# An LSTM decoder on one core: the activated f, and the triples of zeros, i and g, move from SBUF to PSUM

## The edit

The activated f (`forget`) and the triples of zeros, i and g (`cell_by`) no longer lie in SBUF. `forget` shares a PSUM bank with the cell, `cell_by` has a bank to itself. ScalarE writes both and VectorE reads both. The f activation also waits until VectorE has halved the cell of the step before, as both touch the same bank.

```diff
-        self.forget = sb("forget", [P, B])
-        self.cell_by = sb("cell_by", [P, B, 3])
         self.cell_add = sb("cell_add", [P, B, 3])
...
-        self.cell = ctx.enter_context(nc.psum_tensor("cell" + tag, [P, BANK], F32))[:, 0:3 * B]\
-                       .rearrange("p (b k) -> p b k", k=3)
+        state = ctx.enter_context(nc.psum_tensor("state" + tag, [P, BANK], F32))
+        gates = ctx.enter_context(nc.psum_tensor("gates" + tag, [P, BANK], F32))
+        self.cell = state[:, 0:3 * B].rearrange("p (b k) -> p b k", k=3)
+        self.forget = state[:, 4 * B:5 * B]
+        self.cell_by = gates[:, 0:3 * B].rearrange("p (b k) -> p b k", k=3)
...
     def act_step(self, act, t, k):
         act.wait_ge(self.f_ready, t + 1)
+        act.wait_ge(self.half_done, t + 1)
         act.activation(self.forget[:, :], self.z_of(self.z_f, k, B), ACT.Tanh, scale=1.0 / Z_SCALE)\
            .then_inc(self.f_done, 1)
```

## What the kernel has to compute

```python
def step(carry, xw):
    h, c = carry
    z = xw + h @ U
    i, f, g, o = jnp.split(z, 4, axis=-1)
    i = jax.nn.sigmoid(i)
    f = jax.nn.sigmoid(f)
    g = jnp.tanh(g)
    o = jax.nn.sigmoid(o)
    c = f * c + i * g
    h = o * jnp.tanh(c)
    return ((h, c), h)
...
dec = _lstm(rep @ Wd + bd, Ud, return_sequences=True)
```

## Where the time went without the edit

| what | value |
|---|---|
| median time of three runs | 4758.23 us |
| profiled execution, its own time / span of its trace | 4766.31 us / 4764.6 us |
| busy PE / VectorE / ScalarE, share of the span | 64% / 58% / 37% |
| f activations of the decoder (L598): count, first and last start | 1101, 2330.4 and 3988.1 us |
| from one f activation to the next, (3988.1 - 2330.4) / 1100 | 1.507 us |
| scan that makes the cell, SBUF to PSUM, 128x12 (L621) | 192 ns |
| scan that makes the low part, SBUF to SBUF, 128x12 (L647) | 183 ns |
| halving of the cell in one step of the timeline (L633) | starts at 3000.62 us, 0.14 us long |

### Its profile

The page is one execution under the profiler, slowest core; times in us unless marked ns, Lnnn a source line. Parts: engine busy times, 40 slices in busy tenths (PEclk is TensorE's granted clock), DMA queues, the critical chain, the costliest instruction groups (busy, mean ns, idle before and its releaser), DMA issues. The chain is left out here.

```text
span 4764.6 us, 184492 instructions
## 1 busy us (share of the span) xinstructions
PE 3029.1 (64%) x66334; PEld 2474.0 (52%) x66335; DVE 2761.3 (58%) x21839; ACT 1772.7 (37%) x11295; POOL 310.5 (7%) x662
## 2 busy tenths in 40 slices
PE   7958888888888888888644444444444445257286
PEld 3347777777777777777533333333333334156232
DVE  1266666666666666666655555555555554511297
ACT  1044444444444444444433333333333332011043
POOL 5000000000000000000000000000000000243400
PEclk8755555555555555555555555555555555555576
DMA  2010000000000000000200000000000000022000
GB/s 66 0 78 4 5 4 4 4 4 4 4 4 4 4 4 4 4 4 4 39 0 0 0 0 0 0 0 0 0 0 0 0 0 2 10 66 62 15 0 11
DMA packets 78611, 50.02 MB, mean 10 GB/s; under 512 B 64928, under 2 KB 72160, under 8 KB 76896
## 3 DMA queue, kind: packets, MB, share of 16 engines
q1 hardware_dynamic: 55361, 31.38, 2.5%
q10 hardware_dynamic: 17952, 4.46, 0.4%
q0 software_dynamic: 4608, 4.73, 0.4%
HBM read 23.60 MB, written 16.95 MB: 9 GB/s over the span
## 5 line engine op out<-in xcount | busy, mean ns | idle before, releaser
L579 PE MATMUL z_f_dec<-out_sub_dec,U 128*128 128x4 f16 x3303 | 265.4, 173 | 932.3 <-DVE out_sub_dec L638 932.3
L579 PEld LDWEIGHTS z_f_dec<-out_sub_dec,U 128*128 128x128 bf16 (+1 forms) x3303 | 174.2, 109 | 1033.9 <-DVE out_sub_dec L638 1033.9
L460 PE MATMUL z_ifg_fwd<-h_hi_fwd,U 128*128 128x4 f16 x9909 | 445.7, 168 | 306.9 <-issue 206.3
L460 PEld LDWEIGHTS z_ifg_fwd<-h_hi_fwd,U 128*128 128x128 bf16 (+1 forms) x9909 | 353.0, 106 | 388.0 <-issue 211.5
L598 ACT ACTIVATE forget_dec<-z_f_dec 128x4 f32<-128x4 f32 x1101 | 191.5, 174 | 771.6 <-PE z_f_dec L579 771.6
L460 PE MATMUL z_ifg_bwd<-h_hi_bwd,U 128*128 128x4 f16 x9909 | 441.1, 168 | 57.5 <-DVE h_hi_bwd L511 8.1
L614 DVE SCALAR_TENSOR_TENSOR cell_add_dec<-forget_dec,c_half_dec 128x4 f32<-128x4 f32 x1101 | 181.9, 165 | 470.7 <-ACT forget_dec L598 470.7
L460 PEld LDWEIGHTS z_ifg_bwd<-h_hi_bwd,U 128*128 128x128 bf16 (+1 forms) x9909 | 351.1, 106 | 140.7 <-DVE h_hi_bwd L511 112.6
L486 ACT ACTIVATE tanh_c_bwd<-gates_bwd 128x4 f32<-128x4 f32 x1101 | 225.8, 205 | 404.7 <-DVE gates_bwd L498 404.7
L486 ACT ACTIVATE tanh_c_fwd<-gates_fwd 128x4 f32<-128x4 f32 x1101 | 226.1, 205 | 399.6 <-DVE gates_fwd L498 399.6
L579 PE MATMUL z_ig_dec<-out_sub_dec,U 128*128 128x4 f16 x6606 | 362.1, 166 | 0.0
(11 more groups left out here) (359 smaller groups left out, 10307.0 us busy)
## 6 DMA issues: line engine op xcount, KB each, us to landing
raw<-slots SPq DMA_DIRECT2D x68, 128.0 KB, 2.3
slots<-zeros SPq DMA_DIRECT2D x8, 1024.0 KB, 9.8
answers<-res ACTq DMA_DIRECT2D x34, 128.0 KB, 2.1
gamma<-in_L_tok_d_gamma_batched SPq DMA_DIRECT2D x8, 512.0 KB, 8.0
expert_w<-in_L_ffn_W SPq DMA_DIRECT2D x1, 2048.0 KB
slots<-XN,slot POOLq DMA_INDIRECT x72, 2.1
got<-answers,slot POOLq DMA_INDIRECT x72, 2.4
out_h<-R SPq DMA_DIRECT2D x4, 256.0 KB
```

What stands on the lines that cost most here:

```text
L460: return pe.matmul(out, U[part][:, g * H:(g + 1) * H], h[:, :], start=False, stop=last, skip_group_check=True)
L579: return pe.matmul(out, U[part][:, g * H:(g + 1) * H], h, start=False, stop=last, skip_group_check=True)
```

## Forecast, written ahead of the run

A chain of short, latency-bound instructions was taken to bound each of the decoder's 1101 serial steps. About 15 ns less a step gave 17 us less in all: 4741 us, range 4715 to 4770 us.

## Measured

The edit hardly moved the run time (-0.42%).

The changed kernel takes 4740.04 us, the median of seven runs (4736.62 to 4752.52), against 4760.84 us for the kernel before in seven runs. By the medians it is 20.8 us, or 0.4%, faster. The ratio is 0.9958, with a 95% interval of 0.9945 to 0.9971.

What follows compares the result with a forecast made beforehand.

Steps and rivals of the forecast that it cites:

- a chain of short instructions: Decoder's 1101 serial steps, 1.507 us each: latency-bound instructions, not engine throughput, bound a step; f activation and product are on the path.
- in slack: The i and g activation in each decoder step ends 0.14 us before the scan, so its write has slack.
- half of the 32 ns: ScalarE's write of f to PSUM: estimated about 15 ns quicker a step, from reads of 205 against 173 ns.
- no penalty for VectorE in reading PSUM: Product and scan reading PSUM: no added time, as the cell's halving takes 143 ns against 159 ns from SBUF.
- a slower kernel, 4778 us: Decoder: ScalarE's write gains nothing, product and scan add 18 ns a step; chance of slower by over 0.2%: 0.18.
- the added wait free: ScalarE's wait before f for the previous step's halving: long met, as that ends 0.23 us before the activation.

## Looking back

### Why the prediction was right

**The main cause.** Nearly all of the gain comes from one instruction: ScalarE's tanh of f takes 158 ns when it writes PSUM and 174 ns when it writes SBUF. VectorE sits idle for that result in every one of the 1101 dependent steps, so the 16 ns come off every step. With f alone moved, and the wait that goes with it, the kernel took 4743.55 us against 4761.44 (estimated ratio 0.9959, where the whole change gave 0.9958), and the decoder's stretch shrank by 19.3 us, where the whole change took off 19.9. The wait is not what brings this: with the wait added and nothing moved the kernel took 4764.57 us.

**What bounds the step.** The prediction took a step as a chain of short instructions. In it stand f's activation, then VectorE's product (1 + f) * c/2, then the scan that makes the new cell, while the activation of i and g ends early, in slack. That holds: with the triples of zeros, i and g alone moved, the i and g activation became 19 ns shorter, from 181 to 162 ns, and the decoder took 1657.5 us instead of 1657.7. Shortening an activation that ended 0.14 us before its reader started brought next to nothing.

**The size.** No row showed ScalarE writing PSUM, so the prediction took half of the 32 ns by which ScalarE reads PSUM faster than SBUF: 15 ns a step, 17 us in all. The activation gave 16 ns, and the step 18 ns, 20.8 us by the times. The estimate priced the write alone. The product became 1 ns shorter with f in PSUM. The scan became 1 ns shorter too, but it did so as well with the triples alone moved, when the decoder gained only 0.2 us; where the rest of the 18 ns comes from the runs do not show. Half of the read's advantage was a guess, and only its outcome supports it. That 4741 us was forecast and 4740.04 measured is in part luck too: the gain was some 4 us larger than forecast, and the kernel before came out 2.6 us slower (4760.84 us in seven runs, against 4758.23 in the three that the forecast started from). The Trainium skill says, in "ScalarE: Activation LUTs", section "Step-by-step: what each stage is for", that PSUM is the lower-latency destination of an ACTIVATE. The trace agrees, 158 against 174 ns.

**VectorE's reads.** The prediction saw no penalty for VectorE in reading PSUM, from a halving of the cell out of PSUM that took 143 ns beside a two-operation instruction out of SBUF at 159 ns. That comparison mixed the operand's place with the number of operations, but what it was used for holds: the product takes 164 ns with f in PSUM and 165 with f in SBUF, and the scan 191 ns with the triples in PSUM against 192. The prediction also allowed for a slower kernel, 4778 us, at 9 ns more for each PSUM operand that VectorE reads, though its range ended at 4770. The 9 ns were the difference between two scans of which one writes PSUM (192 ns) and the other SBUF (183 ns). They differ in more than that, and no run shows what makes it; for reads the direct comparison shows no such price. The Trainium skill gives VectorE an access overhead of about 60 ns on SBUF and about 125 ns on PSUM ("Perfetto Trace Analysis", Optimizing Scalar/DVE Operations). By those figures the product could have grown by about 65 ns, an estimate from the two. The trace does not agree for these small instructions: the product became 1 ns shorter.

**The wait.** The prediction called the added wait free, as the halving of the cell that it waits for is done 0.23 us before f starts (0.22 us in the trace after). With the wait alone added, the kernel took 4764.57 against 4761.44 us, an estimated ratio of 1.0005 with an interval of 0.9996 to 1.0014. The decoder took 2.0 us more in the one profiled execution of each, about 1.6 ns in every step and one more long step. So it is cheap, but the runs do not show that it costs nothing at all.

### What to carry to other kernels

In a chain of dependent steps with few elements each, place a tile by the engine whose access is on the chain. Here a small result of ScalarE that VectorE waits for was worth putting in a free corner of a PSUM bank, and the timeline told beforehand which instruction had slack. Move the tile that the chain waits for and leave the ones in slack: here f alone, beside the cell in a bank already in use, brought nearly all of the gain, while the triples took a bank of their own for 0.2 us. For an effect of 0.4%, compare the changed stretch itself, first to last start. The untouched stages ahead of the decoder ended anywhere between 2325.0 and 2335.3 us in the profiled executions of the five kernels, a spread of half the effect.

### What was not expected of the hardware

Moving an operand of VectorE from SBUF to PSUM did not make the instruction longer. The product took 165 or 166 ns in the three kernels with f in SBUF and 164 ns in the two with f in PSUM. The scan went from 192 to 191 ns, but it took 191 as well when f alone was moved and its own operands stayed in SBUF, so that nanosecond cannot be put down to the operand alone. ScalarE's gain in writing PSUM did not come with 4 elements alone: it was 16 ns for 128x4 and 19 ns for 128x8 written with a stride of three.
